# Bias rows of four residual additions, moved from GpSimd passes into the products' PSUM banks

### Which function is being tuned?

```python
# L0 cross-attention
return out @ fc_w.T + fc_b
# L0 feed-forward: base = hidden_states @ W.T + b
return base + ALPHA * delta
# L3 self-attention
out = jnp.einsum('bqhd,hdm->bqm', z, W_O) + b_O
# L3 cross-attention
return out @ Wo.T + bo
...
x = x + _L0_xattn_ref(ctx_1024, _layernorm(x, axis=-1), ctx_1024, ...)
x = x + _L0_ffn_ref(_layernorm(x, axis=-1), ...)
```

### Which lines change?

The "bias" steps and their semaphore go. A product of ones (one partition of the pattern sumb) with the row, repeated over the tiles, opens the bank, and the products that follow accumulate onto it. TensorE waits for the rows' transfer (ld_r) and for the pattern before its first step.

```diff
-        return ([[("o", X0, c)]] + ln(2, c) + [[("bias", 2, c), ("f0", c)]] + ln(3, c)
+        return ([[("o", X0, c)]] + ln(2, c) + [[("f0", c)]] + ln(3, c)
...
+            def add_bias(key, name, tiles):
+                u = new(key)
+                mm(u[:, 0:tiles * D], spread(sumb[0:1, 0:1], [[0, P]]), spread(sR[0:1, OFF_R[name][0]:], [[0, tiles], [1, D]]),
+                   True, False, skip_group_check=True)
...
-            def to_tokens(key, w, src, c):
+            def to_tokens(key, w, src, c, biased=False):
-                u = new(key)
+                u = bank(key) if biased else new(key)
                 for i in range(HT):
                     t = HT * c + i
-                    last = mm(u[:, i * P:(i + 1) * P], src[:, t * P:(t + 1) * P], w)
+                    last = mm(u[:, i * P:(i + 1) * P], src[:, t * P:(t + 1) * P], w, not biased, not biased or i == HT - 1,
+                              skip_group_check=biased)
...
             pe.wait_ge(ld_a, 16)
             pe.wait_ge(ld_h, 16)
+            pe.wait_ge(ld_r, 16)
+            pe.wait_ge(sum_pattern, 2)
...
                 elif kind == "o":
                     a, c = args
+                    if a != A0:
+                        add_bias(("o", a, c), "fcb" if a == X0 else "bo3", HT)
                     read(pe, ("val", a, HP * c + HP - 2))
                     read(pe, ("val", a, HP * c + HP - 1))
-                    to_tokens(("o", a, c), W(OUTW[a]), oT, c)
+                    to_tokens(("o", a, c), W(OUTW[a]), oT, c, a != A0)
...
                     c, = args
+                    add_bias(("f0", c), "ffb", HT)
                     read(pe, "lo3")
                     read(pe, ("lnT", 2, c))
-                    to_tokens(("f0", c), weff[:, :], yT, c)
+                    to_tokens(("f0", c), weff[:, :], yT, c, True)
...
                 elif kind == "o3":
                     t, = args
-                    u = new(("o3", t))
+                    if t == 0:
+                        read(pe, "bvo")
+                    add_bias(("o3", t), "bO3", 1)
+                    u = bank(("o3", t))
                     freed(pe, ("T", A3, 2 * t))
                     freed(pe, ("T", A3, 2 * t + 1))
                     for i in range(8):
-                        m = mm(u[:, 0:P], zT[:, t % 2, i, :], w3o[:, i, :], i == 0, i == 7)
+                        m = mm(u[:, 0:P], zT[:, t % 2, i, :], w3o[:, i, :], False, i == 7, skip_group_check=True)
...
             def add_x(key, c, biased=None):
                 full(dve, key)
-                if biased:
-                    dve.wait_ge(x_biased, nth("bias", biased, c) + 1)
...
-                elif kind == "bias":
-                    L, c = args
-                    pool.wait_ge(ld_r, 16)
-                    if L == 11 and c == 0:
-                        read(pool, "bvo")
-                    pool.wait_ge(ln_y, HT * (nth("apply", L, c) + 1))
-                    xs = x[:, HT * c:HT * (c + 1), :]
-                    name = {1: "fcb", 2: "ffb", 11: "bO3", 12: "bo3"}[L]
-                    p_.tensor_tensor(xs, xs, spread(row(name), [[0, HT], [1, D]]), ALU.add).then_inc(x_biased, 1)
```

More of the change, by code:

```diff
@@ L142 @@
     "M2 gates, half 1": [1, 2, 3],
[1 row of a table removed]
+    "A3 norm, half 0": [3, 4, 5],
     "A3 input, quarter 0": [8, 8, 9, 10, 10, 10, 11, 14, 14, 14, 14, 15, 15, 15],
     "A3 input, quarter 1": [17, 17, 18, 18, 19, 19, 19, 19, 19, 19, 19, 19, 20, 20],
[1 row of a table removed]
+    "A3 norm, half 1": [0, 0, 0],
     "key mask": [2],
@@ L248, in make_schedule @@
         place(fills, f"X0 keys {c}", [[("k", X0, c)], [("spread", X0, c)]])
-        place(fills, f"A0 output, X0 queries {c}", [[("o", A0, c)], *ln(1, c), [("bias", 1, c), ("q", X0, c)]])
+        place(fills, f"A0 output, X0 queries {c}", [[("o", A0, c)], *ln(1, c), [("q", X0, c)]])
         place(fills, f"X0 values {c}", [[("v", X0, c)]])
@@ L279, in make_schedule @@
     place(fills, "M2 gates, half 1", [[("gate", 2, 1)], [], [("rank", 1)]])
-    place(fills, "A3 norm, half 0", ln(11, 0) + [[("bias", 11, 0)]])
+    place(fills, "A3 norm, half 0", ln(11, 0))
     for G in range(2):
@@ L285, in make_schedule @@
     fills = {}
-    place(fills, "A3 norm, half 1", ln(11, 1) + [[("bias", 11, 1)]])
+    place(fills, "A3 norm, half 1", ln(11, 1))
     place(fills, "key mask", [[("pad",)]])
@@ L292, in make_schedule @@
         place(fills, f"X3 clear values {c}", [[("zero_v", c)]])
-        place(fills, f"A3 output, X3 input, half {c}", [*ln(12, c), [("bias", 12, c), ("k", X3, c)], [("q", X3, c), ("spread", X3, c)], [("v", X3, c)]])
+        place(fills, f"A3 output, X3 input, half {c}", [*ln(12, c), [("k", X3, c)], [("q", X3, c), ("spread", X3, c)], [("v", X3, c)]])
     place(fills, "last norm, half 0", [[("o", X3, 0)], *ln(13, 0, False), [("quant", 0)], [("xq", 0)]])
@@ L476, in bass_decoder_kernel @@
         downed = sem("downed")
-        x_biased = sem("x_biased")
         bias_split = sem("bias_split")
@@ L684, in values @@
                 u = new(("val", a, p))
-                if a == A0 and p == 0:
-                    pe.wait_ge(sum_pattern, 2)
                 if p % HP == 0:
@@ L954, in link, with add_x @@
                 dve.wait_ge(dve_step, steps[0])
-            def add_x(key, c, biased=None):
+            def add_x(key, c):
                 full(dve, key)
-                if biased:
-                    dve.wait_ge(x_biased, nth("bias", biased, c) + 1)
                 xs = x[:, HT * c:HT * (c + 1), :].rearrange("p t d -> p (t d)")
@@ L1077, in _ @@
                     a, c = args
-                    add_x(("o", a, c), c, {X0: 1, X3: 12}.get(a))
+                    add_x(("o", a, c), c)
                 elif kind == "f0":
                     c, = args
-                    add_x(("f0", c), c, 2)
+                    add_x(("f0", c), c)
                 elif kind == "cv":
@@ L1297, in _ @@
                     full(dve, key)
-                    dve.wait_ge(x_biased, nth("bias", 11, t // HT) + 1)
                     done(v.tensor_tensor(x[:, t, :], bank(key)[:, 0:P], x[:, t, :], ALU.add), key)
```

### What does the profiler show before the change?

One profiled execution on the slowest core, in us unless ns is written; L12 is line 12 of the kernel. 1 busy time (PEld: TensorE's weight loads), 2 busy tenths in 40 slices (PEclk: granted clock), 3 DMA queues, 4 the chain that ended last, 5 costly groups with the idle time before them and its releaser, 6 DMA issues. The chain is left out here.

```text
span 709.1 us, 13984 instructions
## 1 busy us (share of the span) xinstructions
PE 574.9 (81%) x5667; PEld 436.1 (62%) x5668; DVE 491.7 (69%) x1124; ACT 305.6 (43%) x550; POOL 123.2 (17%) x90
## 2 busy tenths in 40 slices
PE   4977895347998978777999979996987789989644
PEld 1545464236887855545888968775874558856522
DVE  5687677676658478675864473879468597559785
ACT  2655343214335534524333344462344453537346
POOL 3001103101223210131312231111121023410000
PEclk9999999567999999978999999998999899999855
DMA  8120000000232130100122213541004320000000
GB/s 334 60 92 2 1 3 1 1 0 0 67 93 65 45 120 2 46 0 2 45 90 90 89 45 103 151 123 41 1 14 99 69 60 3 2 1 2 2 1 31
DMA packets 17302, 35.40 MB, mean 50 GB/s; under 512 B 1747, under 2 KB 12118, under 8 KB 16982
## 3 DMA queue, kind: packets, MB, share of 16 engines
q1 hardware_dynamic: 17238, 34.50, 16.1%
HBM read 25.58 MB, written 0.52 MB: 37 GB/s over the span
## 5 line engine op out<-in xcount | busy, mean ns | idle before, releaser
L595 PE MATMUL score<-parts 128*128 128x512 f32 x576 | 159.7, 415 | 4.1 <-DVE parts L1235 1.9
L1251 DVE TENSOR_TENSOR pw<-score,pT 128x512 f32<-128x512 f32 x96 | 65.7, 689 | 83.3 <-ACT pT L1483 83.1
L1483 ACT ACTIVATE pT<-score 128x512 f32<-128x512 f32 x96 | 57.1, 597 | 151.5 <-PE score L595 151.5
L595 PEld LDWEIGHTS score<-parts 128*128 128x128 f32 x576 | 104.6, 195 | 24.0 <-DVE parts L1235 2.2
L595 PEld LDWEIGHTS ptb<-moe,pw 128*128 128x128 f32 x768 | 99.1, 193 | 8.4 <-issue 2.9
L595 PE MATMUL ptb<-moe,pw 128*128 128x128 f32 x768 | 101.1, 277 | 0.0
L1575 POOL TENSOR_TENSOR parts<-moe,parts 128x512 fp32r<-128x512 f32 (+1 forms) x32 | 59.1, 1848 | 167.8 <-ACT parts L1471 167.8
L1545 POOL TENSOR_TENSOR rstd<-ve,mhalf 128x4 f32<-128x4 f32 x28 | 28.8, 1027 | 269.1 <-DVE ve L1048 269.0
L1417 ACT ACTIVATE pw<-pw 128x1024 f32<-128x1024 f32 x40 | 42.3, 1057 | 66.5 <-DVE pw L984 66.4
L601 PE MATMUL unit<-sA,y 128*128 128x128 f32 x96 | 20.2, 350 | 50.3 <-DVE y L1054 33.8
L1411 ACT ACTIVATE pT<-ptb 128x512 f32<-128x512 f32 x80 | 43.7, 593 | 38.8 <-PE ptb L753 38.6
(11 more groups left out here) (212 smaller groups left out, 868.6 us busy)
## 6 DMA issues: line engine op xcount, KB each, us to landing
moe<-in_w SPq DMA_DIRECT2D x16, 768.0 KB, 4.4
vb<-km SPq DMA_DIRECT2D x64, 128.0 KB, 2.4
moe<-in_w SPq DMA_DIRECT2D x16, 384.0 KB, 3.3
moe<-in_w3qkv SPq DMA_DIRECT2D x1, 1536.0 KB, 6.4
sB<-in_packB SPq DMA_DIRECT2D x1, 1024.5 KB, 9.8
sA<-in_packA SPq DMA_DIRECT2D x1, 899.5 KB, 5.5
km<-in_wf SPq DMA_DIRECT2D x1, 768.0 KB, 5.6
x<-in_x SPq DMA_DIRECT2D x2, 256.0 KB, 4.4
```

The lines of the kernel that those rows point to most:

```text
L595: return nc.tensor.matmul(o, l, r, start=first, stop=last, **kw)
L1251: v.tensor_tensor(pr[:, k % 4, :], score[k % 2][:, 512:1024], sg[:, k % 2, :], ALU.mult)\
L1483: a_.activation(sg[:, k % 2, :], score[k % 2][:, 0:512], ACT.Silu).then_inc(silued, 1)
```

### What were the times without the change?

| | |
|---|---|
| median of 3 runs (lowest to highest) | 710.93 us (705.92 to 712.14) |
| profiled execution, its own time | 710.89 us |
| its span | 709.1 us |
| PE busy | 574.9 us, 81% |
| DVE busy | 491.7 us, 69% |
| ACT busy | 305.6 us, 43% |
| POOL busy | 123.2 us, 17% |
| mean granted TensorE clock | 0.91 |

### What did the forecast say?

The prediction took chains, not one engine, to bound the kernel where the change acts. Added products 3.3 us and later start 2.6 made 5.9, less about 0.9: 710.9 + 5.0 = 715.9 us, range 710.5 to 720.0.

### What happened to the run time?

Slower: a run takes 2.1% more time than it did.

The changed kernel takes 726.26 us (median of five runs, 721.09 to 728.89), the kernel before 710.93 us in the same runs (705.92 to 714.30). The ratio is 1.0209, with a 95% interval of 1.017 to 1.0248: 14.9 us slower (0.0209 times 710.93), 12.1 to 17.6 by the interval.

The account below looks back on a forecast made before the run.

Parts of the forecast that it names:

- The way: Whole kernel: slower, from 710.9 to 715.9 us; chance of slower by over 1% 0.22, within 1% 0.73.
- GpSimd's passes: Eight bias passes on GpSimd, 1.27 us each: nobody waits for them, so removing them gives back almost nothing.
- The price of an fp32 product: Added TensorE products: 512 columns about 0.5 us each, about 1.0 us at half clock; 128 columns 0.13 us.
- Hidden by a wait: Cross-attention 0, half 1, output product: the added product stands ahead of a wait and costs nothing.
- Half on the path: First feed-forward's half 1: about half of 1.0 us counts; eight small products: half of 0.13 us each, 0.5 together.
- The clock: First feed-forward's half 1 and last attention's output, half 1: TensorE at half clock, about 1.0 us per added 512-column product.
- The start: TensorE's first instruction waits for the bias rows until about 10.7 us, not 8.16; these 2.6 us stay to the end.
- The 0.9 us deducted for slack and help from GpSimd: Whole kernel: some slack and a little help from GpSimd take back about 0.9 of 5.9 us.

### Why was the prediction wrong?

The main cause of the 14.9 us is the added products' own time on TensorE, where VectorE was waiting for the very bank that they open. They are called openers here: 14 products of ones with the bias row, one ahead of each group of products. With TensorE starting as before and the openers kept, the kernel took 721.93 us against 709.53 (by the ratio, 1.0154, 10.9 us more), and in its trace the lag behind the kernel before grew by 10.6 us, all of it in the stages with openers; with neither openers nor the late start, it took 709.42 us (0.9976); with the openers kept in place but in bf16, about 6 us came back.

- The way was right: slower, GpSimd's passes were worth next to nothing (ratio 0.9976 with passes, openers and late start all taken away, 1.0 in its interval), and two costs were named, the late start and the openers. The forecast was 715.9 us, a loss of 5.0 us, and the measured 726.26 us lie 6 us above its upper bound of 720.0 us.
- The price of an fp32 product was halved: this is the step that failed. I read a row of a 512-column product with count 2 and 1.10 us as two products of about 0.5 us each. The kernel issues one such product there; the trace lists every fp32 product as two instructions. The 14 openers appear as 28 instructions, and one of 512 columns takes 1.05 us at full clock and 2.0 us at half, not 0.5 and 1.0. For 128 columns I took 0.13 us and it is 0.42 us from start to start. The same opener in bf16 is one instruction of 0.31 us, 0.53 us at half clock, so fp32 takes 3.4 to 3.8 times as long. The Trainium skill, page "FP8 and Floating Point Precision", section "TensorE Precision Notes", states that true fp32 takes four passes through the array; these two ratios are near that.
- "Hidden by a wait": of the output product of the first cross-attention, half 1, I took the opener as hidden, as TensorE idled ahead of it. It wasn't. The bank that it opens was still held by the value product whose division VectorE was finishing, so the opener waited 0.82 us for VectorE (the products alone had waited 0.91) and ran behind that wait, for 1.05 us; the lag grew by 1.0 us, and by 0.7 us in the kernel whose start was not delayed.
- Half on the path: for the feed-forward's half 1 (1.0 us, half counted) the lag grew by 2.0 us, the opener's whole time. Of the eight small ones (0.13 us each, half counted, 0.5 us in all) five added their whole 0.4 us, at the additions for which VectorE was waiting, and the others nothing that shows, 2.1 us together. So the share was near, and the price was a third of the real one. With the small ones taken back to GpSimd the kernel took 719.49 us, with the feed-forward's two taken back 719.53 us, in either case some 5 us better by the ratios.
- The clock: I used it for half 1 of the feed-forward and for the last cross-attention, where the rows show it (lag 1.8 us for the last opener). The feed-forward of half 0 was taken at full clock, and in the changed kernel it had fallen to half at 120.8 us. So that step lost 3.1 us and not 0.5: 2.0 us for the opener and 1.0 us as its eight products took 2.08 instead of 1.06 us.
- The start: forecast 2.6 us, and it began 3.5 us later in the profiled run (the rows' transfer took 8.1 us and not 7.3, and 0.2 us passed behind it). The wait alone, put into the kernel before, cost 5.9 us (3.6 to 8.2). By the medians the delay stays to the end. In that kernel's one trace it stood at 2.6 to 2.8 us up to 309 us and was down to 0.3 us at 574 us. Why the median loses more than the delay itself stays open.
- The 0.9 us deducted for slack and help from GpSimd had no row behind it. The trace with the wait alone shows next to no slack (3.0 us later at the start, 2.8 at 60 us), and help of that size is neither shown nor excluded: without passes, openers and late start the kernel took between 4.0 us less and 0.6 more.

Put right, the sum is: 0.6, 1.0, 3.1 and 2.0 us for the first layer's openers, 2.1 for the eight small ones, 0.8 and 1.8 for the last cross-attention, 11.4 us together, and 3.5 us for the start: 14.9 us. Measured are 14.9 us, 12.1 to 17.6. That the two agree to the decimal is chance. The wait at the start cost 5.9 us in the median when it stood alone, and in the changed kernel's trace the lag at the addition of the last cross-attention's half 1 is 18.0 us, of which 4.5 grew between the first layer and the last self-attention, where a single small opener stands; the kernel that keeps the openers but starts as before shows no such growth. One execution differs from the next by some microseconds in the stages that the kernels share.

### What carries over to other kernels?

Before pricing a product by a row, count: how many does the source issue there, and how many does the row list? A bias that rides on the tensor engine costs its time where another engine waits for the bank: an opener of 128 columns cost 0.4 us where VectorE had been waiting, and nothing that shows where it had not. An idle spell of TensorE ahead of the opener hides it only if the opener may run in that spell; here its bank was not free until the spell ended. In this kernel an idle engine's eight passes of 1.27 us cost nothing that could be measured, and 14 short products on the engine in the chain cost some 11 us. A wait at the head of an engine's program is not free either when what follows is a chain: a start 3.0 us later cost 5.9 us here (3.6 to 8.2).

### What was not expected?

- The opener in fp32 takes 3.4 times (full clock, 1.05 and 0.31 us) and 3.8 times (half clock, 2.0 and 0.53 us) as long as the same one in bf16, though it reads a single partition.
- The wait at the start made the kernel 5.9 us slower (ratio 1.0083, 1.0051 to 1.0115) for a start that was 3.0 us later in its profiled execution. What the rest is stays open.
- The granted clock in the first 60 us differed between executions in which TensorE has the same instructions up to there: at half around 31 to 35 and 55 to 59 us in the kernel before, at full clock throughout in the changed kernel that waits for the rows only at its first opener.
